# A gated delta-rule layer: convolution, taps and Silu of a channel's two sequences taken as a pair

**Profiler page.** How to read it: one execution, slowest core, us unless ns; L and a number is a source line. 1 busy time by engine, 2 the same in 40 slices (tenths; PEclk the granted TensorE clock), 3 DMA queues, 4 the chain that set the end, 5 groups by cost and what they waited for, 6 DMA issues and landing times.

```text
span 1291.1 us, 26021 instructions
## 1 busy us (share of the span) xinstructions
PE 1177.4 (91%) x9720; PEld 898.3 (70%) x9720; DVE 950.9 (74%) x2193; ACT 706.4 (55%) x1632; POOL 403.7 (31%) x424
## 2 busy tenths in 40 slices
PE   5669999999999999999999999999999998929994
PEld 3338786877777777777786868686868777826563
DVE  5867878878787878797878787878787874463446
ACT  1656757485757565666666576666666654301110
POOL 2412343333434343424243424333333223310000
PEclk9889999999999999999999999999999998868998
DMA  1330303121121212121203030303030104000100
GB/s 56 94 74 18 75 18 70 23 48 44 37 55 17 75 18 70 20 70 21 70 18 74 17 75 9 83 9 84 9 83 9 34 10 116 1 1 13 37 24 33
DMA packets 173292, 55.29 MB, mean 43 GB/s; under 512 B 108304, under 2 KB 173072, under 8 KB 173168
## 3 DMA queue, kind: packets, MB, share of 16 engines
q1 hardware_dynamic: 173168, 53.62, 17.8%
HBM read 46.11 MB, written 7.47 MB: 42 GB/s over the span
## 4 chain that ended last, share of the span: by engine, by line
PE 64%; DVE 20%; ACT 11%; issue 2%; POOL 1%; SPq 1%; DMA 0%; POOLq 0%; DVEq 0%; ACTq 0%
DVE yv L1166 10%; PE bank L625 9%; PE bank L614 8%; PE bank L672 6%; PE bank L736 6%; PE bank L843 5%; PE bank L658 5%; PE bank L688 5%; PE bank L702 4%; PE bank L711 3%; PE bank L597 3%; ACT v L921 3%; PE bank L600 3%; ACT yqk L895 2%; PE bank L854 2%; PE bank L724 2%
## 5 line engine op out<-in xcount | busy, mean ns | idle before, releaser
L473 POOL TENSOR_TENSOR Xm<-Xm,gz 128x512 f32<-128x512 f32 x64 | 81.4, 1272 | 293.7 <-DVE Xm L1312 190.9
L1166 DVE SCALAR_TENSOR_TENSOR yv<-bank,convT,yv 128x511 f32<-128x511 f32 (+2 forms) x192 | 140.1, 744 | 32.6 <-ACT yv L889 28.1
L441 POOL TENSOR_TENSOR dec<-dec,below 128x1024 f32<-128x1024 f32 x32 | 74.9, 2362 | 267.5 <-DMA dec<-decay_rows 267.5
L1166 DVE SCALAR_TENSOR_TENSOR yqk<-bank,convT,yqk 128x511 f32<-128x511 f32 (+2 forms) x192 | 141.7, 746 | 6.5 <-ACT yqk L889 2.0
L736 PE MATMUL bank<-Wo,xT 128*128 128x256 f32 x512 | 122.6, 383 | 14.2 <-ACT xT L985 12.9
L614 PE MATMUL bank<-xnT,Wqk 128*128 128x512 f32 x256 | 121.8, 601 | 6.6 <-DVE yv L1166 6.6
L614 PE MATMUL bank<-xnT,Wv 128*128 128x512 f32 x256 | 123.9, 619 | 2.5 <-DVE attn L1202 2.5
L625 PE MATMUL bank<-Wz,xnT 128*128 128x256 f32 x512 | 122.5, 383 | 0.0
L736 PEld LDWEIGHTS bank<-Wo,xT 128*128 128x128 f32 x512 | 93.3, 190 | 34.3 <-ACT xT L985 14.9
L1285 DVE SCALAR_TENSOR_TENSOR w_<-bank,scal,v 128x128 f32<-128x128 f32 x192 | 54.1, 344 | 70.1 <-PE bank L672 70.1
L625 PEld LDWEIGHTS bank<-Wz,xnT 128*128 128x128 f32 x512 | 96.0, 193 | 12.0
(11 more groups left out here) (182 smaller groups left out, 2443.5 us busy)
## 6 DMA issues: line engine op xcount, KB each, us to landing
dec<-decay_rows SPq DMA_DIRECT2D x32, 512.0 KB, 6.5
Wqk<-L_attn_W_qkvz_dram SPq DMA_DIRECT2D x16, 256.0 KB, 7.7
Wv<-L_attn_W_qkvz_dram SPq DMA_DIRECT2D x16, 256.0 KB, 2.8
Wz<-L_attn_W_qkvz_dram SPq DMA_DIRECT2D x16, 256.0 KB, 3.0
Wo<-L_attn_W_out_dram SPq DMA_DIRECT2D x16, 256.0 KB, 3.3
raw_blocks<-nmat SPq DMA_DIRECT2D x128, 16.0 KB, 1.7
nblk<-raw_blocks SPq DMA_DIRECT2D x16, 128.0 KB, 2.0
inv_blocks<-tblk SPq DMA_DIRECT2D x16, 128.0 KB, 1.7
```

The lines of the kernel that those rows point to most:

```text
L441: po.tensor_tensor(rows, rows, below[:].unsqueeze(1).to_broadcast([P, M // 2, P]), ALU.add).then_inc(s["masked"], 1)
L473: po.tensor_tensor(by_chunk(core, c), by_chunk(core, c), by_chunk(gz, c), ALU.mult).then_inc(s["x_gated"], 1)
L1166: t = d.scalar_tensor_tensor(y_[:, back:], ring_a[j % 4][:, 0:S - back], tap_of(TAPS - 1 - back, h, j), y_[:, back:], ALU.mult, ALU.add)
```

**Old kernel.**

| | before |
|---|---|
| time of the profiled execution | 1292.83 us |
| its span | 1291.1 us |
| mean granted TensorE clock, share of full speed | 0.958 |
| TensorE matmuls busy | 1177.4 us (91%) |
| VectorE busy | 950.9 us (74%), 2193 instructions |
| ScalarE busy | 706.4 us (55%), 1632 instructions |
| GpSimd busy | 403.7 us (31%) |
| chain that ended last | PE 64%, DVE 20%, ACT 11%, issue 2% |
| all convolution steps (L1166) | 192 on values, 140.1 us; 192 on queries and keys, 141.7 us |
| busy in 600 to 670 us (70 us) | PE 67.90, DVE 56.16, ACT 45.12; clock 0.98 |

**Task.**

```python
mixed = jnp.concatenate([q.reshape(B, S, -1), k.reshape(B, S, -1), v.reshape(B, S, -1)], -1)
xp = jnp.pad(mixed, ((0, 0), (KCONV - 1, 0), (0, 0)))
conv = sum((xp[:, j:j + S, :] * conv_weight[:, j] for j in range(KCONV)))
mixed = jax.nn.silu(conv)
...
q = _l2norm(q); k = _l2norm(k)
M = -jnp.tril(einsum('bhnik,bhnjk->bhnij', k_beta, k) * decay, k=-1)
T = solve_triangular(eye - M, eye, lower=True)
# scan over chunks: vn = v_i - kcd_i @ state; out = q_i exp(g) @ state + attn @ vn; state update
x = core * silu(z)
x = x * rsqrt(mean(x * x) + EPS) * norm_weight
return x.reshape(B, S, VD) @ W_out
```

**Change tried.** The eight PSUM tensors of one bank become four of two neighbouring banks. One instruction now handles both sequences of a channel group, so `tap`, `silu` and `conv` go over pairs jp = 0 to 3 in place of j = 0 to 7, and each counts half as often. Tap waits for the projection of the second sequence. The end of a pair's convolution is signalled on one semaphore for both banks (`convolved`), and the waits for a drained or free bank of ring A are restated on it. TensorE's order of work is unchanged. On VectorE and ScalarE the pairs stand mostly where the second or the first of the two stood; at the end of `body` the second query/key pair stands behind the last accumulate.

```diff
-        bank = [ctx.enter_context(nc.psum_tensor(f"bank{i}", [P, 512], F32)) for i in range(8)]
+        banks = [ctx.enter_context(nc.psum_tensor(f"banks{i}", [P, 2, 512], F32)) for i in range(4)]
+        bank = [banks[i // 2][:, i % 2] for i in range(8)]
...
         def drained_from_a(eng, h, kind, i):
-            eng.wait_ge(drained_a[i], h * (JOBS_A // 4) + job_a(h, kind, i) // 4 + 2)
+            if kind in (QKJ, VJ):
+                eng.wait_ge(convolved[i // 2], 2 * h + (1 if kind == QKJ else 2))
+            else:
+                eng.wait_ge(drained_a[i], count_a(h, kind))
...
         def free_a(eng, h, kind, i):
-            eng.wait_ge(drained_a[i], h * (JOBS_A // 4) + job_a(h, kind, i) // 4 + 1)
+            if kind == QKJ:
+                if h == 1:
+                    drained_from_a(eng, 0, VJ, i)
+                elif h:
+                    drained_from_a(eng, h - 2, ZJ, i)
+            elif kind == VJ:
+                drained_from_a(eng, h, QKJ if h else GRAM, i)
+            elif kind == TR_QK:
+                drained_from_a(eng, h, VJ if h else QKJ, i)
...
-        def silu_of(h, j):
-            return yqk[:, h % 3, j] if j < 4 else yv[:, j - 4]
+        def pair_of(h, jp):
+            return yqk[:, h % 3, 2 * jp:2 * jp + 2] if jp < 2 else yv[:, 2 * jp - 4:2 * jp - 2]
...
             def qk_by_token(h, i):
                 free_a(pe, h, TR_QK, i)
-                pe.wait_ge(s["act_done"], h * 8 + i + 1)
+                pe.wait_ge(s["act_done"], h * 4 + i // 2 + 1)
...
-            def tap(h, j):
-                filled_a(a, h, QKJ if j < 4 else VJ, j % 4)
-                a.activation(silu_of(h, j), ring_a[j % 4][:], ACT.Copy, scale=tap_of(TAPS - 1, h, j)
+            def tap(h, jp):
+                filled_a(a, h, QKJ if jp < 2 else VJ, 2 * (jp % 2) + 1)
+                a.activation(pair_of(h, jp), banks[jp % 2][:], ACT.Copy, scale=tap_of(TAPS - 1, h, 2 * jp)
                              ).then_inc(s["tap_done"], 1)
...
-            def silu(h, j):
-                drained_from_a(a, h, QKJ if j < 4 else VJ, j % 4)
-                a.activation(silu_of(h, j), silu_of(h, j), ACT.Silu).then_inc(s["act_done"], 1)
+            def silu(h, jp):
+                drained_from_a(a, h, QKJ if jp < 2 else VJ, 2 * (jp % 2))
+                a.activation(pair_of(h, jp), pair_of(h, jp), ACT.Silu).then_inc(s["act_done"], 1)
...
# ScalarE, body(n)
                 if more:
-                    tap(h, 4)
-                    tap(h, 5)
+                    tap(h, 2)
                 merge(n, "x16")
                 if more:
-                    tap(h, 6)
-                    tap(h, 7)
+                    tap(h, 3)
...
                     decays(n + 2, 0)
-                    tap(n + 2, 0)
                 out_square(n, 1)
...
                 out_square(n, 2)
                 if most:
-                    tap(n + 2, 1)
+                    tap(n + 2, 0)
                 recur(n, 3)
...
                 if most:
-                    tap(n + 2, 2)
                     decays(n + 2, 2)
-                    tap(n + 2, 3)
+                    tap(n + 2, 1)
                     decays(n + 2, 3)
                 out_by_channel(n, 3)
...
                 if most:
-                    for j in range(4):
-                        silu(n + 2, j)
+                    silu(n + 2, 0)
+                    silu(n + 2, 1)
...
# VectorE
-            def conv(h, j):
-                d.wait_ge(s["tap_done"], h * 8 + j + 1)
-                ds = Steps(d, s["conv_step"], h * CONV_STEPS + 2 * j)
-                y_ = silu_of(h, j)
+            def conv(h, jp):
+                d.wait_ge(s["tap_done"], h * 4 + jp + 1)
+                ds = Steps(d, s["conv_step"], h * CONV_STEPS + 2 * jp)
+                y_ = pair_of(h, jp)
                 for back in range(1, TAPS):
                     if back > 1:
                         ds.wait()
-                    t = d.scalar_tensor_tensor(y_[:, back:], ring_a[j % 4][:, 0:S - back],
-                                               tap_of(TAPS - 1 - back, h, j), y_[:, back:], ALU.mult, ALU.add)
+                    t = d.scalar_tensor_tensor(y_[:, :, back:], banks[jp % 2][:, :, 0:S - back],
+                                               tap_of(TAPS - 1 - back, h, 2 * jp), y_[:, :, back:], ALU.mult, ALU.add)
                     if back < TAPS - 1:
                         ds.did(t)
                     else:
-                        t.then_inc(drained_a[j % 4], 1)
+                        t.then_inc(convolved[jp % 2], 1)
...
# VectorE, body(n)
                 if more:
-                    conv(h, 4)
-                    conv(h, 5)
+                    conv(h, 2)
                 merge_u32(n)
                 if more:
-                    conv(h, 6)
-                    conv(h, 7)
+                    conv(h, 3)
...
                     conv(n + 2, 0)
                 accumulate(n, 1)
                 accumulate(n, 2)
+                accumulate(n, 3)
                 if most:
                     conv(n + 2, 1)
-                    conv(n + 2, 2)
-                accumulate(n, 3)
-                if most:
-                    conv(n + 2, 3)
```

More of the change, by code:

```diff
@@ L42 @@
 HALF = BLK // 2
-CONV_STEPS, BASE_STEPS, RR_STEPS, K_STEPS = 2 * 8, 2 * HALF - 3 + 3, 2, 2
+CONV_STEPS, BASE_STEPS, RR_STEPS, K_STEPS = 2 * 4, 2 * HALF - 3 + 3, 2, 2
 MASKED = -1e30
@@ L214, in build @@
             "f_w_loaded0", "f_w_loaded1", "f_w_loaded2", "f_w_loaded3", "f_gu", "f_silu", "f_h", "f_down", "f_y", "comb_ready", "acc_cleared", "layer_done")}
+        convolved = [sem(f"convolved{i}") for i in range(2)]
         drained_a = [sem(f"drained_a{i}") for i in range(4)]
@@ L220, in filled_a, with count_a @@
             eng.wait_ge(s["filled_a"], h * JOBS_A + job_a(h, kind, i) + 2)
+        def count_a(h, kind):
+            if kind == ZJ:
+                return 3 * h + (5 if h < NK - 1 else 3)
+            return (3 * h if h else 1) + (kind == GRAM)
         def drained_from_a(eng, h, kind, i):
-            eng.wait_ge(drained_a[i], h * (JOBS_A // 4) + job_a(h, kind, i) // 4 + 2)
+            if kind in (QKJ, VJ):
+                eng.wait_ge(convolved[i // 2], 2 * h + (1 if kind == QKJ else 2))
+            else:
+                eng.wait_ge(drained_a[i], count_a(h, kind))
         def free_a(eng, h, kind, i):
-            eng.wait_ge(drained_a[i], h * (JOBS_A // 4) + job_a(h, kind, i) // 4 + 1)
+            if kind == QKJ:
[7 more added lines that the diff above has]
+                drained_from_a(eng, h, VJ if h else QKJ, i)
+            elif kind == GRAM:
+                drained_from_a(eng, h, TR_QK, i)
+            else:
+                drained_from_a(eng, *((h + 1, GRAM) if h < NK - 1 else (h - 1, ZJ)), i)
         def filled_b(eng, n, j):
@@ L640, in v_by_token @@
                 free_b(pe, n, j)
-                pe.wait_ge(s["act_done"], h * 8 + (7 if i < 2 else 8))
+                pe.wait_ge(s["act_done"], h * 4 + 4)
                 for t in range(4):
@@ L1007, in body @@
                 if more:
-                    silu(h, 4)
-                    silu(h, 5)
+                    silu(h, 2)
                 z_silu(n, 0)
@@ L1016, in body @@
                 if more:
-                    silu(h, 6)
-                    silu(h, 7)
+                    silu(h, 3)
                 recur(n, 2)
@@ L1045, in body @@
                 if most:
-                    for j in range(4):
-                        silu(n + 2, j)
+                    silu(n + 2, 0)
+                    silu(n + 2, 1)
             tap(0, 0)
-            tap(0, 1)
             gate_exps()
             a.wait_ge(s["pro_dve"], PRO_DVE)
[L1053 to L1056, removed]
+            tap(0, 1)
+            silu(0, 0)
+            silu(0, 1)
             for i in range(4):
@@ L1060, in _ @@
                 decays(0, part)
[L1061 to L1068, removed]
+            tap(0, 2)
+            tap(0, 3)
+            silu(0, 2)
+            silu(0, 3)
+            tap(1, 0)
+            tap(1, 1)
+            silu(1, 0)
+            silu(1, 1)
             for i in range(4):
@@ L1094, in _ @@
             d.sem_inc(s["f_y"], 4)
-            for q in drained_a:
-                d.sem_inc(q, 1 + job_a(0, QKJ, 0) // 4)
             for q in drained_b:
@@ L1378, in body @@
                 accumulate(n, 2)
+                accumulate(n, 3)
                 if most:
                     conv(n + 2, 1)
-                    conv(n + 2, 2)
-                accumulate(n, 3)
-                if most:
-                    conv(n + 2, 3)
             conv(0, 0)
+            gate_scalars()
             conv(0, 1)
-            gate_scalars()
-            conv(0, 2)
-            conv(0, 3)
             for i in range(4):
@@ L1394, in _ @@
             decayed(0)
-            conv(0, 4)
-            conv(0, 5)
-            conv(0, 6)
+            conv(0, 2)
             invert_halves(0, 1, HALF)
@@ L1400, in _ @@
             join_halves(0, 1)
```

(6 more changed lines are left out.)

**Predicted.** TensorE was taken to set the pace, except at channel turns, where ScalarE and VectorE latency counts. 3.5 us over 14 channels, +49 us, less about 2 us at the start, gave 1338 us, range 1309 to 1358.

**Outcome.** Run time went up by 6.1%.

The changed kernel takes 1373.38 us, the median of 4 runs (1366.64 to 1376.54), beside 1292.3 us for the kernel before (median of 4). The ratio is 1.0608, 95% interval 1.057 to 1.0646: slower by 6.1%. That is above the predicted 1338 us and outside the range of 1309 to 1358 us. Ratios and intervals are those of fast runs; one later kernel, the last of the experiments, had two slow ones among its ten, of 1673.81 and 6645.52 us.

A forecast was written before the change was run, and what follows sets the result against it.

The forecast's parts named there:

- What bounds the kernel: Steady state: TensorE sets the pace, working 67.9 of 70 us; at the channel turn the chain runs through ScalarE and VectorE.
- A pair's step: VectorE convolution step over both sequences: 1.35 us, three in 4.0 us, against 4.5 us for two sequences.
- The wait: Channel turn: late query/key pair delays Silu, value tap and second value pair; TensorE's fourth transpose goes about 4 us late.
- The latency: Channel turn: of the about 4 us delay on TensorE, 3.5 us counted per channel, as part may be absorbed.
- The start: Kernel start, where VectorE's convolutions are on the chain: the change gives back about 2 us.
- The way to the other side: TensorE finds other work for the waits; shorter VectorE and ScalarE work takes 2 us of stalls per channel: 1280 us.

The follow-up runs named there:

- the last of the experiments: The changed kernel with the second query/key pair back ahead of the last accumulate and the second value pair's tap and convolution by sequence: 1296.7 us, ratio to before 1.0012.

**Why the forecast had the right sign and too small a size.**

**The main cause.** The change makes the value convolutions end later on VectorE, and in-order TensorE then stands before its third transpose of queries and keys for 3.1 us in each channel, where it stood twice for about half a us (0.70 and 0.41 us in one channel). With the second query/key pair put back ahead of the last accumulate, and the second value pair's tap and convolution done sequence by sequence again, the period of a channel went back from 71.68 to 66.51 us (before 66.71) and the kernel from 1373.38 to 1296.7 us, equal to before within its interval. All else of the change was still in it, and in channels where the clock did not fall it cost 0.2 us each (66.2 against 66.0 us). So these two places hold the steady-state loss of 69.5 us over the 14 channels measured. The first alone gave 15 us back and the splitting of the convolution alone 29 us; they hide each other, as a pair that starts early still has to wait for the second sequence's projection and tap, and a split pair that starts late still ends late.

**What bounds the kernel.** The forecast said TensorE by its order, and the latency of ScalarE and VectorE at the turn of the channel. Right: 37 us less convolution work on VectorE brought nothing, and the same late convolution cost 31 us less once a merge stood ahead of the wait. The Trainium skill, Perfetto Trace Analysis, section "Optimizing Scalar/DVE Operations", has the matching rule: "If Scalar/Vector aren't saturated, but are causing bubbles on other engines, breaking up instructions may allow work to be completed sooner." The traces agree: VectorE was 66% busy in the changed kernel, and splitting the one pair was faster by 29 us though VectorE worked 0.6 us more per channel.

**A pair's step.** Estimated at 1.35 us, measured 1.28 us (three in 3.9 us instead of 4.0). The forecast's own figures, 0.76 us for 511 columns and 0.32 us per 255 more, add up to 1.40 us and not to 1.35. The 511 further columns cost 0.53 us, not 0.64; the estimate had extrapolated from another instruction of 256 columns. The error is 0.1 us per pair. The Trainium skill, VectorE: DVE Perf Modes, section on the TRN2 errata, gives an instruction from PSUM 120 cycles of 0.96 GHz plus, without a perf mode, one cycle per element; an estimate from it is 0.53 us for 511 further elements, and 0.66 us for the whole step of 511. The trace agrees on the further elements, 0.53 us, but the whole step took 0.75 us.

**The wait.** The forecast followed it step by step: the query/key pair late behind the accumulate, Silu waiting, the value tap late, both late transposes at the end of the second value pair, the merge no longer hidden. Each appears in the trace. Counted from the last accumulate, the second value pair ends at 17.3 us, where 17.1 us were forecast, but the fourth transpose starts at 20.2 us, where 18.9 us were forecast. Transpose and merge took 2.89 us there at the low clock, where the forecast put 1.9 us; at full clock, with useless matmuls in the wait, they took 1.72 us. That the fourth transpose stood some 4 us later than before, as forecast, is thus partly luck: 1.2 us of it are the clock's. With three useless matmuls filling the wait, so that only latency is left, the period was 69.15 us; a channel of before whose clock never fell took 66.0 us. The latency is thus worth 3.1 us per channel; 3.5 were forecast.

**The step that failed: the sum had no term for the clock.** The granted clock falls to 0.50 (1.2 GHz) within the 3.1 us wait and stands there for 6.8 us, over 5.7 us of matmuls that all lie on the path. Three useless matmuls in the wait, which shorten nothing, kept it at 1.00 and took 42 us off (1330.88 us). Before, the clock fell too, but only in 7 of 14 channels and for less work (one transpose and the products behind it): periods of 67.2 to 67.6 instead of 66.0 us, 0.7 us on average. The fall costs 2.5 us in every channel after, 1.8 us more than before: 14 channels make 26 us of the 35 us between the forecast of 1338 us and the time measured. With all else as measured and without these 26 us the kernel would have taken some 1347 us, inside the forecast's range. What decides in which channels of the kernel before the clock fell stays open. The Trainium skill, TensorE: Matmul & The Clock Gate, Part 1, says that "the default state is throttled, and activity releases the throttle". The trace agrees in direction: in the changed kernel the clock fell while TensorE had nothing to do, and came back 5.7 us after it had resumed. In one turn of the kernel before it fell at about 633.6 us, although TensorE's longest wait in that turn was 0.70 us.

**The start.** Forecast: 2 us back, since VectorE's convolutions are on the chain there. Measured: 8.2 us lost up to the first channel's solve (L688 of before). About half is the first channel's own turn, a fifteenth stretch of the same kind that the forecast did not count: from its first merge to its solve 33.4 us, before 29.3 us, and with both places put back 29.8 us. The other 4.1 us stand before it: head 1's third and fourth projections both waited 9.2 us for the paired convolution of head 0's values, where before only the fourth had waited, 6.6 us. Both then ran at clock 0.50, 6.8 us together, where before one did, 3.8 us. That is read from the two traces; no kernel tested it. With both places put back this wait was still there, 9.9 us. How much of these 4.1 us the change makes stays open: four further kernels that differ from the changed one only behind this point reached the first merge between 82.7 and 87.9 us, the changed one at 85.2 us, the kernel before at 81.1 us.

The sum by what was measured is 14 x (3.1 + 1.8) + 8.2 + 0.5 = 77 us, where the last term lies behind the last solve read, against 78.2 us between the spans; its terms are read from these same spans, so that it closes is no further proof. The forecast's 14 x 3.5 - 2 = 47 us had the mechanism of the wait. It lacked the clock (26 us), had the start 10 us too low, and the latency 6 us too high.

**The way to the other side.** TensorE was to find other work for the waits, and VectorE's and ScalarE's savings were to shorten its stalls. TensorE, which keeps the program's order, found none (its wait was 3.1 us in every channel), and the savings fell where TensorE was not waiting.

**What to carry to other kernels.**

Joining two instructions saves their fixed cost (0.2 us of 1.5 us for two steps here), but the first result is then ready only with the second, and work can start only when both inputs are there. Ask of each pair whether an in-order engine near its limit waits for the first half. Where it does, leave that pair split, and where it cannot be split, put ready work of the waiting engine ahead of the wait. When a change lengthens an idle stretch of TensorE, price what the granted clock will be over the matmuls behind it, from a stretch of the trace where it has already fallen.

**What the runs showed of the hardware.**

- Useless matmuls were worth their time: three float32 matmuls of 512 columns in a wait of 3.1 us kept the granted clock at 1.00 and saved 2.5 us per channel, since the 1.20 us merge otherwise took 1.92 us and the 1.89 us of products 2.84 us.
- Filling beyond the wait was nearly neutral: seven such matmuls delayed the path by 3.0 us, and the period grew by 0.36 us only, as the clock stayed at 1.00.
- One VectorE or ScalarE instruction read two neighbouring PSUM banks at no extra cost that shows: 1.28 us for 1022 columns over two banks against 0.75 us for 511 in one, and 1.11 us for a tap against 0.68 us.
